# Attention steps laid out anew: state and expert counts summed in PSUM, second norm on ScalarE

**Profiler page.** The page is one execution under the profiler, slowest core; times in us unless marked ns, Lnnn a source line. Parts: engine busy times, 40 slices in busy tenths (PEclk is TensorE's granted clock), DMA queues, the critical chain, the costliest instruction groups (busy, mean ns, idle before and its releaser), DMA issues.

```text
span 773.7 us, 19254 instructions
## 1 busy us (share of the span) xinstructions
PE 677.7 (88%) x4501; PEld 499.2 (65%) x4502; DVE 561.6 (73%) x2557; ACT 388.5 (50%) x1014; POOL 394.9 (51%) x467
## 2 busy tenths in 40 slices
PE   6788898888888889888795999999999999979990
PEld 5356566555566556565453888888888888835550
DVE  2887899999999999999563566656565556527774
ACT  1354456555455555555322666666666666620100
POOL 3014355444654455544561566666666566547665
PEclk9997999999999999999897999999999999998996
DMA  9996111111211111111365554555555455339984
GB/s 292 309 302 217 51 71 64 64 57 65 73 61 66 55 71 71 57 64 65 127 208 169 151 161 153 155 158 155 159 155 159 143 162 159 119 134 322 301 290 147
DMA packets 73826, 111.52 MB, mean 144 GB/s; under 512 B 11446, under 2 KB 56379, under 8 KB 73792
## 3 DMA queue, kind: packets, MB, share of 16 engines
q1 hardware_dynamic: 57088, 72.15, 30.8%
q0 software_dynamic: 14592, 36.87, 12.9%
q10 hardware_dynamic: 2112, 2.10, 0.9%
HBM read 63.47 MB, written 51.78 MB: 149 GB/s over the span
## 4 chain that ended last, share of the span: by engine, by line
PE 70%; ACT 8%; issue 7%; DMA 6%; DVE 4%; POOL 3%; POOLq 1%; SPq 1%; ACTq 0%; DVEq 0%
PE ps L776 17%; PE ps L798 8%; PE ps L673 6%; PE ps L648 5%; PE ps L791 4%; ACT work L821 4%; PE ps L635 4%; PE ps L624 4%; PE ps L668 3%; PE ps L681 3%; PE ps L618 3%; ACT work L857 2%; PE ps L738 2%; PE ps L785 2%; PE ps L743 2%
## 5 line engine op out<-in xcount | busy, mean ns | idle before, releaser
L557 POOL DMA_INDIRECT pair_rows<-work,dest x160 | 157.4, 984 | 120.1 <-issue 93.5
L519 POOL DMA_INDIRECT slots<-row,slot_i x128 | 127.7, 998 | 112.9 <-DVE slot_i L1104 86.4
L776 PE MATMUL ps<-w,work 128*128 x640 | 166.7, 383 | 0.5 <-issue 0.3
L776 PEld LDWEIGHTS ps<-w,work 128*128 128x128 f32 x640 | 121.9, 192 | 19.2 <-issue 2.9
L1217 DVE COPY work<-ps 128x128 f32<-128x128 f32 x160 | 46.7, 292 | 77.2 <-PE ps L785 75.1
L821 ACT ACTIVATE work<-ps 128x1024 f32<-128x1024 f32 x64 | 65.9, 1031 | 63.0 <-PE ps L624 63.0
L798 PE MATMUL ps<-w2e,work 128*128 x320 | 95.9, 382 | 0.7 <-DVE work L1217 0.5
L901 ACT ACTIVATE work<-ps,wt 128x256 f32<-128x256 f32 x160 | 75.7, 473 | 14.7 <-PE ps L798 2.5
L891 ACT ACTIVATE work<-ps 128x128 f32<-128x128 f32 x160 | 44.3, 277 | 64.3 <-PE ps L776 64.3
L894 ACT COPY work<-ps 128x256 f32<-128x256 f32 x160 | 59.5, 372 | 25.4 <-PE ps L791 17.4
L791 PE MATMUL ps<-ident,work 128*128 128x128 f32 x320 | 61.9, 276 | 8.2 <-DMA work<-slots 8.2
(11 more groups left out here) (180 smaller groups left out, 1380.1 us busy)
## 6 DMA issues: line engine op xcount, KB each, us to landing
work<-slots SPq DMA_DIRECT2D x160, 136.0 KB
w<-pair_rows SPq DMA_DIRECT2D x32, 512.0 KB, 4.7
w2e<-in_L_ffn_W_dram SPq DMA_DIRECT2D x1, 4096.0 KB, 24.0
h2T_dram<-work SPq DMA_DIRECT2D x32, 128.0 KB
out_dram<-w SPq DMA_DIRECT2D x32, 128.0 KB, 3.7
x_all<-in_L_attn_x_dram SPq DMA_DIRECT2D x3, 1280.0 KB, 12.9
pair_rows<-work,dest POOLq DMA_INDIRECT x160
slots<-no_row SPq DMA_DIRECT2D x17, 136.0 KB, 2.9
```

The costliest lines, as they stand in the source:

```text
L519: gp.indirect_dma_start(slots, bass.IndirectOffsetOnAxis(ap=slot_i[:, tile.p, k:k + 1], axis=0), row[:, tile.p, :], None).then_inc(scatter ...
L557: gp.indirect_dma_start(pair_rows, bass.IndirectOffsetOnAxis(ap=dest[:, q, :], axis=0), yb[:, q % 4, :], None, bounds_check=N * TOPK - 1, ...
L776: mm = pe.matmul(ps[:, 2 + q % 2, 0:2 * HE], xbT[:, q, j, :], w13[:, ds(e, 1), j, :].rearrange("p o n -> p (o n)"), start=(j == 0), stop=( ...
```

**Old kernel.**

| | before |
|---|---|
| median of 3 runs | 773.08 us (770.29 to 775.18) |
| the profiled execution's own time | 775.32 us |
| its span | 773.7 us |
| granted TensorE clock, mean | 0.966 |
| TensorE busy | 677.7 us (88%) |
| VectorE busy | 561.6 us (73%) |
| ScalarE busy | 388.5 us (50%) |
| GpSimd busy | 394.9 us (51%) |
| DMA moved | 111.52 MB |

**Reference program.**

```python
h = _layernorm(x) * (1 + ca) + sa
q, k, v = jnp.split(jnp.matmul(h, w.T), 3, axis=2)
k_exp = jnp.exp(k * scale) + 1e-06
k_norm = jnp.cumsum(k_exp, axis=time)
qs = jax.nn.softmax(q * scale, axis=-1) / k_norm
# per token: carry += k_t v_t^T (per head); y_t = qs_t . carry
x = x + ga * (y @ w_out)
h = _layernorm(x) * (1 + cb) + sb
scores = softmax(h @ Wg); weights, indices = top_k(scores, 4)
# each expert takes its first C = 2048 pairs, in token order
y[tok] += swiglu(h[tok], W1[e], W2[e], W3[e]) * weight
x = x + gb * (y + swiglu(h, Ws1, Ws2, Ws3))
```

**Change tried.** The stages move. The first norm, Q, K, V and the transposed K of a tile now all belong to t0; the softmax's end, the sums of K, and the scores to t1 (the last thing in TensorE's step); values to t2; projection and second norm to t3; logits, the choice of experts and the row to t4; ranks and all four scatters to t5. The sum of K and V products stays in one PSUM bank, in which matmuls accumulate without a start flag; VectorE copies it with the heads' mask. Expert counts accumulate in the same bank by matmuls with the bf16 one-hot choices: first with a mask of tokens before, then with the rest. The epsilon of K, the scale and shift of the second norm and the copy of the row go to ScalarE; the row is transposed back from the modulated transpose. Modulation rows of both batches are made ahead of the steps.

```diff
-            def attention(t2):
+            def scores(t1):
...
+            def values(t2):
+                for j in range(KD):
+                    pe.matmul(ps[:, Q_BANK, j * P:(j + 1) * P], state[:, t2.p, j, :], qT[:, t2.p, j, :],
+                              start=(j == 0), stop=False, skip_group_check=True)
                 ge(pe, s["att_raw"], 2 * t2.n + 2)
...
+            def to_rank(t5, weights):
+                for k in range(TOPK):
+                    mm = pe.matmul(ps[:, S_BANK, D:D + E], weights[:, :], chosen[:, t5.p, k, :], start=False, stop=True,
+                                   skip_group_check=True)
                 return mm
...
+# TensorE, order in a step (each after its waits):
+                if t2: # ds: k_exp x v_dense into S_BANK, start=False
+                if t4: # logits
+                if t0: # nT
+                if t3: # proj
+                if t4: # rowT: transposes of h2T into A_BANK
+                if t5: to_rank(t5, before_bf).then_inc(s["rank_mm"], 1)
+                if t0: # K and V, then Q
+                if t1: # q_softT into A_BANK + 3
+                if t5: to_rank(t5, rest_bf).then_inc(s["rest_mm"], 1)
+                if t0: # kT
+                if t2: values(t2)
+                if t3: # n2T
+                if t1: scores(t1)
...
# ScalarE, new or moved
+                    for j in range(KD):
+                        i = act.activation(h2T[:, t4.p, j, :], ps[:, KV_BANK, j * P:(j + 1) * P], ACT.Identity,
+                                           bias=modcol2[:, 0, j, t4.b:t4.b + 1], scale=modcol2[:, 1, j, t4.b:t4.b + 1])
+                    ge(act, scattered[t4.p], 16 * TOPK * t4.pair)
+                    act.copy(row[:, t4.p, 0:D], ps[:, A_BANK, 0:D]).then_inc(s["row_d"], 1)
+                    act.activation(k_exp[:, t0.p, :], k_raw[:, :], ACT.Identity, bias=k_least[:, :]).then_inc(s["k_exp_d"], 1)
+                    act.activation(n2[:, :], x_of(t3.n), ACT.Identity, bias=ln2_shift[:, :], scale=ln2_rstd[:, :])\
...
# VectorE, gone
-                    dve.tensor_tensor(state[:, :, :], state[:, :, :], state_add[:, :, :], ALU.add)
-                    dve.tensor_scalar(k_exp[:, t1.p, :], k_raw[:, :], 1e-6, None, ALU.add)
-                        dve.tensor_reduce(taken[:, :], chosen[:, :, :].rearrange("p k e -> p e k"), AX.X, ALU.add)
-                    dve.tensor_tensor(slot_no[:, :], ps[:, X_BANK, 320:320 + E], region_of[:, :], ALU.add)
-                    dve.tensor_tensor(taken_sum[:, :], taken_sum[:, :], taken[:, :], ALU.add)
-                    dve.scalar_tensor_tensor(out=h2_mid[:, :], in0=x_of(t3.n), scalar=ln2_mv[:, 0:1], in1=modrow[:, t3.b, 2, :],
-                    dve.scalar_tensor_tensor(out=row[:, t3.p, 0:D], in0=h2_mid[:, :], scalar=ln2_rstd[:, :],
...
# GpSimd
-                if t5:
-                    scatter_rows(t5, range(2, TOPK))
...
-                if t4:
-                    ge_all(gp, (s["slot_i_d"], t4.n + 1))
-                    scatter_rows(t4, range(2))
+                if t5:
+                    ge_all(gp, (s["slot_i_d"], t5.n + 1), (s["weight_d"], t5.n + 1), (s["row_d"], t5.n + 1))
+                    for k in range(TOPK):
+                        gp.indirect_dma_start(slots, bass.IndirectOffsetOnAxis(ap=slot_i[:, t5.p, k:k + 1], axis=0),
```

More of the change, by code:

```diff
@@ L484, in _ @@
             made = 0
-            for t, v in ((ident, 0.0), (before_bf, 1.0), (own_head, 1.0), (no_row, 0.0), (ident_bf, 0.0), (later_bf, 0.0)):
+            for t, v in ((ident, 0.0), (before_bf, 1.0), (rest_bf, 1.0), (own_head, 1.0), (no_row, 0.0), (row, 0.0), (ident_bf, 0.0), (later_bf, 0.0)):
                 gp.memset(t[:], v).then_inc(s["const_a"], 1)
@@ L498, in _ @@
             gp.iota(block_no[:, :], [[P, 2]], base=0, channel_multiplier=1, allow_small_or_imprecise_dtypes=True)
-            gp.iota(token4[:, :], [[0, 1]], base=0, channel_multiplier=TOPK, allow_small_or_imprecise_dtypes=True)
             gp.wait_ge(s["const_a"], made)
+            for p in range(2):
+                gp.iota(row[:, p, META:META + 1], [[0, 1]], base=(p - 2) * TOPK * P, channel_multiplier=TOPK,
+                        allow_small_or_imprecise_dtypes=True)
             gp.affine_select(out=ident[:, :], in_=ident[:, :], compare_op=ALU.not_equal, fill=1.0, base=0,
@@ L515, in _ @@
                              pattern=[[HD, 8], [0, HD]], channel_multiplier=-1).then_inc(s["const_done"], 1)
[L517 to L520, removed]
             def step(t0, t1, t2, t3, t4, t5):
                 if t0:
-                    ge(gp, s["ln1_var_d"], t0.n + 1)
-                    ge(gp, s["n1_d"], t0.n)
+                    ge_all(gp, (s["ln1_var_d"], t0.n + 1), (s["n1_d"], t0.n))
@@ L607, in _ @@
             pe.wait_ge(s["wide_done"], 1)
-            modulation_rows(0, [0])
+            for b in range(B):
+                modulation_rows(b)
             pe.wait_ge(s["wT_done"], 1)
-            def attention(t2):
-                if isinstance(t2.n, int) and t2.n == 0:
-                    pe.wait_ge(s["wo_done"], B)
+            for i in range(2):
+                for o in range(KD):
+                    for j in range(KD):
+                        at = (3 + i) * D + P * o
+                        mm = pe.matmul(ps[:, S_BANK, 4 * i + 2 * o:4 * i + 2 * o + 2], wmod_sb[:, j, at:at + P], c_silu[:, j, :],
+                                       start=(j == 0), stop=(j == KD - 1))
+            mm.then_inc(s["modcol2_mm"], 1)
+            def scores(t1):
+                if isinstance(t1.n, int) and t1.n == 0:
+                    pe.wait_ge(s["wo_done"], 1)
                     pe.wait_ge(s["wg_in"], 16)
-                ge(pe, s["att_raw"], 2 * t2.n)
+                ge(pe, s["qT_d"], t1.n + 1)
                 for r in range(PAIRS):
@@ L662, in step @@
             def step(t0, t1, t2, t3, t4, t5):
[L663 to L666, removed]
+                if t2:
+                    ge(pe, s["v_d"], t2.n + 1)
+                    ge(pe, s["state_d"], t2.n + 1)
                     for j in range(KD):
[L668 to L671, removed]
-                    for j in range(KD):
[L673 to L676, removed]
+                        mm = pe.matmul(ps[:, S_BANK, j * P:(j + 1) * P], k_exp[:, t2.p, j * P:(j + 1) * P],
+                                       v_dense(t2.p, j), start=False, stop=True, skip_group_check=True)
+                    mm.then_inc(s["ds_mm"], 1)
+                if t4:
+                    if t3:
+                        ge(pe, s["y_out"], t3.n + 1)
+                    ge(pe, s["h2T_d"], t4.n + 1)
+                    for j in range(KD):
+                        mm = pe.matmul(ps[:, Q_BANK, 256:256 + E], h2T[:, t4.p, j, :], wg_sb[:, j, :],
+                                       start=(j == 0), stop=(j == KD - 1))
+                    mm.then_inc(s["logit_mm"], 1)
+                if t0:
+                    if t1:
+                        ge(pe, s["v_d"], t1.n + 1)
+                    ge(pe, s["n1_d"], t0.n + 1)
+                    for j in range(KD):
+                        mm = pe.transpose(ps[:, KV_BANK, j * P:(j + 1) * P], n1[:, j * P:(j + 1) * P], ident[:, :])
+                    mm.then_inc(s["nT_d"], 1)
                 if t3:
+                    if t1:
+                        ge(pe, s["q_off_d"], t1.n + 1)
                     ge(pe, s["y_out"], t3.n + 1)
-                    ge(pe, s["x1_d"], t3.n)
                     for j in range(KD):
@@ L692, in step @@
-                if t3 and t3.last and t3.b == B - 1:
-                    pe.wait_ge(s["shared_in"], 48)
-                    shared_up(0, 0, 1, 0)
-                if t2:
-                    attention(t2)
+                    if t2:
+                        ge(pe, s["att_raw"], 2 * t2.n + 1)
+                    for j in range(KD):
+                        mm = pe.transpose(ps[:, A_BANK, j * P:(j + 1) * P], h2T[:, t4.p, j, :], ident[:, :])
+                    mm.then_inc(s["rowT_mm"], 1)
+                if t5:
+                    ge(pe, s["chosen_d"], t5.n + 1)
+                    to_rank(t5, before_bf).then_inc(s["rank_mm"], 1)
@@ new lines, in step @@
+                if t0:
+                    ge(pe, s["hT_d"], t0.n + 1)
+                    for j in range(KD):
+                        mm = pe.matmul(ps[:, KV_BANK, :], hT[:, j, :], wT[:, j, D:3 * D], start=(j == 0), stop=(j == KD - 1))
+                    mm.then_inc(s["kv_d"], 1)
+                    if t3:
+                        ge(pe, s["x1_d"], t3.n + 1)
+                    for j in range(KD):
+                        mm = pe.matmul(ps[:, Y_BANK, 0:D], hT[:, j, :], wT[:, j, 0:D], start=(j == 0), stop=(j == KD - 1))
+                    mm.then_inc(s["q_d"], 1)
@@ L702, in step @@
+                    mm.then_inc(s["q_softT_mm"], 1)
+                if t5:
+                    ge(pe, s["slot_of_d"], t5.n + 1)
+                    to_rank(t5, rest_bf).then_inc(s["rest_mm"], 1)
+                if t0:
```

(167 more changed lines are left out.)

366 lines of the change are left out of this document (124 added, 242 removed).

**Predicted.** The prediction took TensorE to set the pace of the attention steps, with VectorE nearly as full before the change: 773 - 6 (steps) - 7 (early stall) + 5 (start) - 1 (drain) = 764 us, range 751 to 784.

**Outcome.** Change in run time: +1.1%.

The changed kernel takes 781.97 us (median of 4 runs, 781.16 to 783.19); the kernel before, beside it, 772.74 us (770.29 to 775.18). The ratio is 1.0114, with a 95% interval of 1.0084 to 1.0143: slower by 1.1%, about 9 us, where 764 us was forecast.

A forecast was written before the change was run, and what follows sets the result against it.

The forecast's parts named there:

- the drain holds one more stage, but skips a late scatter wait: -1 us: Drain after the last tiles: one more stage to pass through, but a late wait for a scatter avoided, net -1 us.
- The start, "+5 us": Start of the kernel: both batches' modulation rows now come before the first tile, costing about +5 us.
- The early stall, "-7 us": Early attention steps: VectorE's stall for a scatter landing of 6.39 us, about 7 us, should mostly go.
- The steps, forecast at -6 us with TensorE setting the pace at 10.6 us: Attention steps: 0.8 us idle goes, transposes (0.44) and rank matmuls (0.2) come in; 0.2 us net, 32 tiles, about -6 us.
- TensorE idles 0.8 us in a step of the kernel before: Between a tile's scores and values, 3.05 us around ScalarE's copy of the scores: some 0.8 us estimated idle, to go.
- The strongest way to the other side: One tile's run from first norm to query offset in one VectorE step: 0.8 us more each, about 790 us; no separate chance.

**Why the prediction was wrong.**

The kernel was forecast 9 us faster (773 to 764 us) and came out 9 us slower. The main cause: the regular steps got shorter, and that stretch of the kernel by 11.2 us, but the start and the drain of the six-stage pipeline grew by 8.4 and 11.0 us. By these stretches of the profiled spans the forecast missed by 17 us: 12.0 at the drain, 3.4 at the start, and 1.8 between them. Experiments bear it out: with the drain's waits reordered, the shared expert's work put behind the last ranks, the first norm put ahead of the gates and four GpSimd products moved out of the middle, the kernel took 761.04 us, 9.3 us less than the kernel before. Not all of that need be loss taken back, since the kernel before also has shared matmuls ahead of its last ranks.

**The step that failed: "the drain holds one more stage, but skips a late scatter wait: -1 us".** It measured +11.0 us. The prediction looked at a scatter wait in the drain of before and took it that the new layout, which gives a scatter a whole step to land, could have none. That holds only while steps are some 10 us long. In the drain, steps have little work, and the copy of a row still waits for the scatter issued one step earlier; ScalarE waited 12.5 us in three steps, and by its fixed order so did the weights that the next scatter needed and the next norm. With that copy last in its step and VectorE's shift of the second norm moved up, 6.0 us of the time went. Another 7.4 us went when the shared matmuls (eight of them took 5.88 us, partly at the low clock) and products no longer stood ahead of the last ranks and the table. The kernel before has such matmuls there as well, but they held its ranks up by 1.6 us and those of the changed kernel by 4.2 us; the prediction did not price it. How much of the 7.4 us is due to the change stays open.

**The start, "+5 us": measured +8.4 us.** The mechanism was right, the size was not. VectorE now does the first part of both batches' gates, the columns and a clearing before the first norm. TensorE waited 3.5 us for it, and its K and V matmuls took 3.65 us (before: 1.88 us), the granted clock of 20 to 40 us being 0.60 (before: 0.91). The prediction had no price for the clock. With the first norm in front, 3.5 us of the time came back; the rest of the +8.4 us was not tried.

**The early stall, "-7 us": it went.** The two norms that were 16.7 us apart before (some 6 us over a step) have no counterpart; no run tested that stall alone. But a new stall in the middle took about half of it back: GpSimd's 2.76 us of gated weights stand in both kernels at the same step, but in the changed one the first norm's power (one over the root of its variance) behind them feeds the head of TensorE's step, and the two steps became 25.4 us instead of 22.3.

**The steps, forecast at -6 us with TensorE setting the pace at 10.6 us: right in sign, wrong in what bounds them, and near in size by luck.** They fell by 0.35 us, from 10.74 to 10.39 us, where 0.2 us was forecast. Two misreadings nearly made up for each other. The prediction took it that TensorE idles 0.8 us in a step of the kernel before; it idles 1.4 us (busy for 65.42 of the 75.09 us from 102.79 to 177.88, seven steps). Besides the copy of the scores it waits for the softmaxed queries, as here (timeline of the kernel before):

```profile
225.47 0.41 PE L716 MATMUL ps<-ident,work 128*128 128x128 f32 x2 [0.97 <-ACT work L851]
...
227.00 1.08 PE L635 MATMUL ps<-work 128*32 128x128 f32 x32 [0.45 <-ACT work L821]
```

And the idle time did not go: 0.7 us a step was left (busy for 67.91 of the 72.72 us from 104.43 to 177.15, seven steps). So TensorE was not full; the step was set by GpSimd, which did not appear in the sum. All four scatters of a tile are now issued in one run, 1.27 us apart, the last one ends at 155.74 us, and the power of the next tile's norm comes behind it although its input was there at 154.63. With only the fourth scatter moved behind the power, the step was 9.5 us and the kernel took 759.26 us. So without that wait the layout's gain in the steps is more than three times what it showed (10.74 to 9.51 us), and this wait alone is larger than the loss that was measured.

**The strongest way to the other side, hand-overs that take 11.4 us where TensorE takes 10.6, all 32 steps slower,** did not happen: the steps got shorter. The kernel got slower outside the regular steps, where the prediction named no rival.

The chain of waits of the changed kernel has 5.19 us and 2.44 us from the start of the fourth scatter's issue to the row copy that it released, with about 1 us of issue in it. The Trainium skill (DMA: Bandwidth & Descriptors, Anatomy of one DMA) says that a DMA issued by GpSimd has a fixed cost of about 2 us, mostly the receipt from the memory that was written. The second landing agrees with it; the first took 3 us more, and no run shows why.

**What to carry to other kernels.**

Price the start and the drain of a software pipeline apart from its steps: a wait that a full step hides comes out in the drain, where steps are short and each engine's fixed order turns one wait for a DMA into a wait of everything behind it. Where a change bundles small operations on an engine that is half idle (here four scatters on GpSimd, 50% busy), look at what stands next in that engine's queue and who is at the head of the bottleneck's step; the busy share doesn't show it, the idle time with its releaser does. And before a reordering is credited with taking back what a change lost, look whether the kernel before had the same order.

**What the runs showed of the hardware that was not expected.**

A wait of TensorE of 3.4 us cost more than itself. In the middle of the changed kernel the granted clock was 0.50 from 201 to 204 us, behind such a wait, and the four K and V matmuls took 3.46 us instead of 1.96 us; with the wait gone (GpSimd's products moved away) the clock there was 1.00 and they took 1.96 us. At the start, behind a wait of 3.5 us, they took 3.65 us instead of 1.88 us. These rows fit two levels, 1.2 and 2.4 GHz (3.65 to 1.88 us is a ratio of 1.94). The Trainium skill (TensorE: Matmul & The Clock Gate, Part 1) names these two as the clocks of an idle and of a busy TensorE, and the trace agrees, with 0.50 and 1.00.

The four scatters of a tile cost GpSimd 1.27 us each from start to start (0.96 us of issue and 0.30 us between), about 5 us a tile; in a step of 10 us that is half of the engine's time in one piece.
